# All 39 fields of a second cross layer split into high and low parts, with the low parts made by two engines

## The edit

All 39 fields are split; there are five rounds, the last of seven fields, and no plain weighing is left. The low parts of W2 are made by GpSimd, those of `G` still by VectorE. TensorE runs the rounds as a loop (first, three in a loop, last) where the code before was written out.

```diff
-ROUNDS = F // ROUND
-SPLIT_FIELDS = ROUNDS * ROUND
-PLAIN_FIRST = [SPLIT_FIELDS, SPLIT_FIELDS + 2, SPLIT_FIELDS + 4, SPLIT_FIELDS + 6, F]
+ROUNDS = -(-F // ROUND)
+LAST_ROUND = F - (ROUNDS - 1) * ROUND
...
-            body(ROUNDS - 1, ROUND, last=True)
+            body(ROUNDS - 1, LAST_ROUND, last=True)
...
+            def w2_low(r, n, first=False, last=False):
+                for i in range(0, n, FG):
+                    cols = min(FG, n - i) * M
+                    pool.wait_ge(w2h_ready, r * (ROUND // FG) + (i // FG + 1))
+                    nc.gpsimd.tensor_tensor(w2l[i // FG][:, 0:cols], w2[:, bass.ds(r * ROUND + i, cols // M), :]
+                                            .rearrange("p f m -> p (f m)"), w2h[i // FG][:, 0:cols].bitcast(fp32),
+                                            ALU.subtract).then_inc(w2l_ready, 1)
+
+            rounds(pool, w2_low)
...
             def g_low(r, n, first=False, last=False):
                 for i in range(0, n, 2):
                     two = min(2, n - i)
-                    if i % FG == 0:
-                        cols = min(FG, n - i) * M
-                        dve.wait_ge(w2h_ready, r * (ROUND // FG) + (i // FG + 1))
-                        nc.vector.tensor_tensor(w2l[i // FG][:, 0:cols], w2[:, bass.ds(r * ROUND + i, cols // M), :]
-                                                .rearrange("p f m -> p (f m)"), w2h[i // FG][:, 0:cols].bitcast(fp32),
-                                                ALU.subtract).then_inc(w2l_ready, 1)
                     dve.wait_ge(gh_ready, r * ROUND + (i + two))
...
-            def weigh_plain(r):
-                for f in range(PLAIN_FIRST[r], PLAIN_FIRST[r + 1]):
-                    nc.tensor.matmul(OUT2P[:, :], w2[:, f, :], G[:, f, :], start=(f == SPLIT_FIELDS), stop=False)
-
-            def weigh_g(r, last=False):
-                for i in range(ROUND):
+            def weigh_g(r, n, first=False, last=False):
+                for i in range(n):
...
-                    nc.tensor.matmul(OUT2P[:, :], high, gh[i], start=False, stop=False)
+                    nc.tensor.matmul(OUT2P[:, :], high, gh[i], start=(first and i == 0), stop=False)
...
-            pe.wait_ge(w2_in, 16)
-            for r in range(ROUNDS):
-                weigh_plain(r)
-                weigh_g(r, last=(r == ROUNDS - 1))
+            rounds(pe, weigh_g)
```

More of the change, by code:

```diff
@@ L855, in _ @@
             rounds(dve, g_low)
-            dve.wait_ge(g_used, SPLIT_FIELDS)
+            dve.wait_ge(g_used, F)
             for half in halves:
@@ L1059, in weigh_g @@
                     high, low = w2h[i // FG][:, at], w2l[i // FG][:, at]
-                    nc.tensor.matmul(OUT2P[:, :], high, gh[i], start=False, stop=False)
+                    nc.tensor.matmul(OUT2P[:, :], high, gh[i], start=(first and i == 0), stop=False)
                     nc.tensor.matmul(OUT2P[:, :], low, gh[i], start=False, stop=False)
                     nc.tensor.matmul(OUT2P[:, :], high, gl[i], start=False,
-                                     stop=(last and i == ROUND - 1)).then_inc(g_used, 1)
-            pe.wait_ge(w2_in, 16)
-            for r in range(ROUNDS):
-                weigh_plain(r)
-                weigh_g(r, last=(r == ROUNDS - 1))
+                                     stop=(last and i == n - 1)).then_inc(g_used, 1)
+            rounds(pe, weigh_g)
             for i, half in enumerate(halves):
```

## The program it belongs to

```python
x0 = xk = e                                     # (B=512, F=39, D=16)
for W in (f0, f1, f2):                          # W: (39*39 or 128*39, 128)
    z = einsum('bfd,bgd->bfgd', x0, xk).reshape(B, -1, D)
    xk = einsum('bpd,pm->bmd', z, W)
    outs.append(xk)
z = sum(concatenate(outs, axis=1), axis=-1)     # (B, 3*128)
h = concatenate([z, dense_ctx], axis=1)
y = relu(relu(h @ W_top1 + b_top1) @ W_top2 + b_top2) @ W_top3
```

## The kernel as it stood

| | |
|---|---|
| median of 3 runs | 649.34 us (648.24 to 651.46) |
| the profiled execution, its own time | 649.21 us |
| its span | 647.4 us |
| TensorE matmul, busy | 631.8 us (98%) |
| VectorE, busy | 545.2 us (84%) |
| GpSimd, busy | 491.5 us (76%) |
| ScalarE, busy | 432.5 us (67%) |

### Its profile

The page is one execution under the profiler, slowest core; times in us unless marked ns, Lnnn a source line. Parts: engine busy times, 40 slices in busy tenths (PEclk is TensorE's granted clock), DMA queues, the critical chain, the costliest instruction groups (busy, mean ns, idle before and its releaser), DMA issues.

```text
span 647.4 us, 13181 instructions
## 1 busy us (share of the span) xinstructions
PE 631.8 (98%) x2601; PEld 471.1 (73%) x2601; DVE 545.2 (84%) x1698; ACT 432.5 (67%) x1369; POOL 491.5 (76%) x502
## 2 busy tenths in 40 slices
PE   6889999999999999999999999999999999999998
PEld 6665777777777777777777777776777776777674
DVE  3777999898889899999989898987998898887672
ACT  3644676876767767767677676775676776685661
POOL 6787788989888888888898888868888975567000
PEclk9899999999999999999999999999999999999999
DMA  6441405041221304040504122140505041320000
GB/s 233 115 127 45 146 5 156 2 130 29 87 71 44 114 12 146 12 147 3 155 3 124 35 79 80 34 124 3 156 3 151 8 125 31 137 108 1 1 0 2
DMA packets 34461, 48.26 MB, mean 75 GB/s; under 512 B 8044, under 2 KB 16165, under 8 KB 34188
## 3 DMA queue, kind: packets, MB, share of 16 engines
q1 hardware_dynamic: 29292, 46.75, 22.8%
q0 software_dynamic: 5152, 1.32, 2.4%
HBM read 45.52 MB, written 2.52 MB: 74 GB/s over the span
## 4 chain that ended last, share of the span: by engine, by line
PE 82%; POOL 5%; DMA 4%; issue 3%; SPq 2%; DVE 2%; ACT 1%; DVEq 0%; POOLq 0%; ACTq 0%
PE Y L955 19%; PE Y L957 19%; PE Y L956 19%; PE X L882 11%; PE MISC L916 5%; DMA w<-x_scratch 2%; POOL emb L440 2%; PE Y L1062 1%; PE Y L1060 1%; PE Y L1061 1%; PE Y L1084 1%; POOL emb L434 1%; PE Y L1050 1%; DVE accd L766 1%; POOL sum L469 1%
## 5 line engine op out<-in xcount | busy, mean ns | idle before, releaser
L766 DVE SCALAR_TENSOR_TENSOR accd<-Y,x0t,accd 128x128 f32<-128x128 f32 x1216 | 334.5, 340 | 29.2 <-PE Y L957 27.0
L590 ACT ACTIVATE prod<-Y,x0t 128x128 f32<-128x128 f32 x1024 | 290.4, 376 | 40.3 <-PE Y L957 38.5
L955 PE MATMUL Y<-w1h,x1h 128*128 128x512 f32 (+1 forms) x640 | 289.4, 452 | 0.5 <-DVE accd L766 0.3
L957 PE MATMUL Y<-w1h,x1l 128*128 128x512 f32 (+1 forms) x640 | 247.2, 386 | 0.0
L956 PE MATMUL Y<-w1l,x1h 128*128 128x512 f32 (+1 forms) x640 | 247.1, 386 | 0.0
L434 POOL DMA_INDIRECT emb<-in_tables,rows_now x140 | 135.8, 970 | 35.4 <-issue 24.0
L955 PEld LDWEIGHTS Y<-w1h,x1h 128*128 128x128 f32 x640 | 120.4, 188 | 42.5 <-DVE accd L766 10.7
L956 PEld LDWEIGHTS Y<-w1l,x1h 128*128 128x128 f32 x640 | 120.6, 188 | 40.6 <-issue 15.1
L957 PEld LDWEIGHTS Y<-w1h,x1l 128*128 128x128 f32 x640 | 120.2, 188 | 24.1
L560 ACT COPY G<-MISC 128x320 f32 (+1 forms) x64 | 47.3, 740 | 82.8 <-PE MISC L916 81.9
L469 POOL TENSOR_TENSOR sum<-sum,accd 128x512 f32<-128x512 f32 x64 | 83.3, 1302 | 22.6 <-DVE accd L766 20.7
(11 more groups left out here) (129 smaller groups left out, 391.3 us busy)
## 6 DMA issues: line engine op xcount, KB each, us to landing
w<-x_scratch SPq DMA_DIRECT2D x90, 256.0 KB
w<-x_scratch SPq DMA_DIRECT2D x30, 252.0 KB
w<-x_scratch SPq DMA_DIRECT2D x45, 78.0 KB
w<-in_w SPq DMA_DIRECT2D x1, 2496.0 KB, 8.7
emb<-in_tables,rows_now POOLq DMA_INDIRECT x140
x_scratch<-emb SPq DMA_DIRECT2D x42, 48.8 KB
w<-x_scratch SPq DMA_DIRECT2D x6, 192.0 KB
G<-in_w SPq DMA_DIRECT2D x1, 1024.0 KB, 5.0
```

What stands on the lines that cost most here:

```text
L590: done = nc.scalar.activation(prod[:, par, a, i * M:(i + 1) * M], Y[(k * NG + g) % NY][:, i * M:(i + 1) * M], ACT.Copy, scale=x0t[:, k, f: ...
L766: nc.vector.scalar_tensor_tensor(out=acc, in0=src, scalar=x0t[:, k, f:f + 1], in1=other, op0=ALU.mult, op1=ALU.add).then_inc(acc_step, 1)
L955: nc.tensor.matmul(out_y, x1h[:, here], w1h[:, cols], start=True, stop=False)
L957: nc.tensor.matmul(out_y, x1l[:, here], w1h[:, cols], start=False, stop=True).then_inc(y_done, 1)
```

## Forecast, written ahead of the run

TensorE plus an uncovered refill were taken to bound the stage: from 604.50 us, four rounds of 6.06 us and seven last fields (4.80 us) end at 633.54, 1.1 us later. Predicted 650.3 us, 8 chances in 10 for 648.0 to 652.0.

## On the chip

Change in run time: +0.77%.

The kernel takes 653.70 us (median of 9 runs, 652.17 to 656.79) against 649.35 us before (9 runs, 648.11 to 651.46): ratio 1.0077, 95% interval 1.0062 to 1.0092. That is 4 to 6 us slower by the interval; the forecast was about 1 us slower. The profiled execution took 652.17 us, with a span of 649.9 us.

The account below looks back on a forecast made before the run.

Parts of the forecast that it names:

- TensorE sets the length of the stage before, without a wait: Behind the loop, before the change: the chain runs on TensorE alone from 604.50 to 632.48 us, never waiting for an operand.
- the worth of the exchange on TensorE: Behind the loop: seven plain fields become split ones, 7 x (0.86 - 0.686) = 1.2 us gained on TensorE.
- the plain fields hid a refill which nothing hides after the change: Rounds behind the loop: the buffers' refill, 3.16 us from TensorE letting a group go to its next start, becomes uncovered.
- forecast 6.06 us: A round after the change: 3.16 us refill + 4 x 0.686 us products + 0.16 us drain of the last product.
- The step that failed: In the refill: GpSimd's low part of W2, 1.29 us from about 609.9, fits below VectorE's pair, done at 612.01.
- slack, about 0.8 us: In the refill: subtracted from the 1.29 us more for each GpSimd low part when pricing the slower end.
- The strongest way to a slower end: Refill rounds: GpSimd holds the pairs up by slow fp32r writes or slowing VectorE; 2 us, 652.4 us; no own chance.
- taking the low part of W2 off VectorE shortens nothing: In the refill: VectorE's own low part of W2 did not delay the pair, so removing it gains nothing.

## Afterwards

### Why the prediction was wrong

**The main cause.** The kernel is 4.35 us slower by the medians because the stage behind the loop, from the first product into `OUT2P` to VectorE's copy of the sum, is 4.01 us longer in the traces (31.99 for 27.98 us). Of these, 2.57 us come from moving the low parts of W2 to GpSimd: with all 39 fields split and these low parts made by VectorE the stage lasted 29.42 us. VectorE makes the low parts of `G` for two fields at a time (a pair), with both inputs in SBUF, and such a pair waits while GpSimd's subtraction reads SBUF. The first pair of a round took 1.55 to 1.98 us, instead of 1.24 us, and TensorE waits for that pair in each of four rounds. The other 1.44 us are the refill of the buffers, from TensorE's last use of a group of four fields to its first use of the new ones, which the plain fields covered before.

That it is GpSimd's subtraction that holds VectorE up was shown by two runs in which GpSimd's work was needed by nobody: a dead subtraction beside VectorE made the stage 5.85 us longer than the 29.42 us without it, and filling scratch with zeros for 1 us a group made it no longer (29.39 us). The subtraction reads SBUF and the fill only writes it; no run parts the reading from other ways in which the two differ.

The Trainium skill, "SBUF — State Buffer", section "Who interferes with whom", says that a VectorE instruction with two SBUF inputs contends with a GpSimd instruction that reads SBUF and not with one that only writes it, and its rules for kernel authors say that the second to issue is blocked until the first is done. The traces here agree: 0.83 us lost by VectorE's low part of W2 beside a dead subtraction in seven of ten groups, none beside a fill, and in the kernel after first pairs that end 1.08 to 1.10 us after GpSimd when they were issued during its work.

**Step by step.**

- That TensorE sets the length of the stage before, without a wait, held: it was busy 27.94 of the stage's 27.98 us. So did the worth of the exchange on TensorE, seven plain fields at 0.86 us for split ones at 0.686 us, a gain of 1.2 us that was then lost to waits.
- That the plain fields hid a refill which nothing hides after the change was right. With only their place changed, all in front of the first round, the stage grew by 2.17 us; with all fields split and GpSimd idle it grew by 1.44 us, where 1.1 us was forecast. A round in which nothing but this refill held TensorE measured 6.18 us, forecast 6.06 us: the first product after a wait holds the chain for 0.50 us, where the sum had put a product and 0.16 us of drain, 0.39 us.
- The step that failed is the one that took GpSimd's low part of W2 to fit below VectorE's pair, and so put nothing for it into the sum. It compared the times at which the results would be ready and found slack, about 0.8 us; but the two operations were in flight together, and in the traces the one issued second was held until the first was done. The forecast took VectorE's pair to be 1.18 us, as it was when VectorE did all these subtractions itself, one after another; on the path it came to 1.55, 1.85, 1.85 and 1.98 us. Against the kernel in which VectorE makes both low parts, the five rounds are 0.30, 0.62, 0.57, 0.75 and 0.33 us longer, the 2.57 us that the sum left out.
- The strongest way to a slower end was named as GpSimd holding the pairs up, one way of it by slowing VectorE beside it, at 652.4 us. That is what happened, but its price had another working: GpSimd's own result coming 1.29 us later, less the slack of 0.8 us, where VectorE's pair itself was held and no slack helped. It came out 0.9 us too low, at 1.1 us of refill and 2 us of hold where the stage showed 1.44 and 2.57 us. The range ended at 652.0 us, short of this rival's own time, and the 7 chances in 100 were for a loss over 0.5%, which begins at 652.6 us, beyond it; so the rival was named, but no stated chance was its own.
- That taking the low part of W2 off VectorE shortens nothing was right, and too mild: on VectorE it takes 0.69 us, while on GpSimd it adds 1.16 us to the turns that the two engines take, so the two together needed longer than VectorE alone.

The two parts of the change cost more together than apart: moving the low parts to GpSimd while the plain fields stayed cost 0.60 us of stage (ratio 1.0009, not distinguishable from none), and splitting all fields without GpSimd 1.44 us; both at once 4.01 us. The plain fields covered a hold that the change lengthened and uncovered together.

Why the loop, which the change leaves alone, takes a different time from trace to trace stays open: the stage began at 603.0 to 607.7 us in the seven traces of kernels that share it.

### What to carry to other kernels

Before handing a subtraction from VectorE to GpSimd, look at what VectorE runs at that moment: if that has two inputs in SBUF and GpSimd's operation reads SBUF, expect the two to take turns as these subtractions did, and add their times on the path instead of comparing when each would be ready. Work that is slower than its replacement on the engine that sets a stage's length (0.86 us for a plain field, 0.686 us for a split one) can be what covers a buffer's refill; find the length of that refill, from the last use to the first use of the new contents, before taking the cover away. Here the one set of buffers was covered with about 1 us to spare in a round (6.18 us under 7.21 us); taking the cover away and lengthening the refill in one change lost both.

### What the runs showed of the hardware that was not expected

- Two fp32 subtractions with both inputs in SBUF, one on VectorE and one on GpSimd, did not run at the same time though both were issued: the second ended a nearly fixed time behind the first (1.08 to 1.10 us for VectorE's 128x1024 pair, 0.55 us for its 128x512, 1.15 to 1.16 us for GpSimd's 128x512). That is 0.11 to 0.14 us less than each took alone (1.22, 0.69 and 1.27 us). For the first pairs this held whether 0.45 or 0.88 us of GpSimd's work was still to come when they were issued.
- An operation of VectorE with one large input in PSUM was not held. In the loop of the kernel before, four multiply-adds of a PSUM and an SBUF input took 1.12 us while GpSimd was idle (at 576.75 us), 0.28 us each, and eleven took 2.94 us, 0.27 us each, with an addition of GpSimd inside their time, which kept its 1.29 us:

```profile
586.24 2.94 DVE L766 SCALAR_TENSOR_TENSOR accd<-Y,x0t,accd 128x128 f32<-128x128 f32 x11 [0.23 <-PE Y L957]
586.86 1.29 POOL L462 TENSOR_TENSOR sum<-sum,prod 128x512 f32<-128x512 f32 x1
```

- Two fills of 128x512 by GpSimd (1.0 us) beside the same subtractions of VectorE cost these nothing that the trace can show (1.222 us in the mean for a pair, 1.221 us without).
- A rounding subtraction to fp32r on GpSimd was no slower than its fp32 addition of that size: 1.27 us against 1.29 us in the loop.
